# Four unsent blocks instead of two, eight tiles finished ahead of the third piece, and norms moved to ScalarE at the end of a routed kernel

### Which function is being tuned?

```python
def attn(x):
    bound = circ_conv(x, bind_key)
    d = sigmoid(decay)
    decay_matrix = where(causal, d ** max(diff, 0), 0)
    return x + gate * circ_corr(einsum('ts,bsd->btd', decay_matrix, bound), unbind_key)

def ffn(x):
    xt = x.reshape(-1, h)
    probs = softmax(xt @ router_w)
    top_p, top_i = top_k(probs, 2)
    out = 0
    for e in range(8):
        gate_e = sum(where(top_i == e, top_p, 0), axis=-1)
        out = out + gate_e[:, None] * (gelu(xt @ w1[e]) @ w2[e])
    return out

x = x + layernorm(attn(layernorm(x)))
x = x + layernorm(ffn(layernorm(x)))
```

### What does the change do?

Blocks 35 to 38 are no longer sent (two more than before). Two tiles, 14 and 15, get one-hot products: blocks 35 and 36 for both tiles, 37 and 38 for the last alone; the products of 35 and 36 stand between the w1 product of block 38 and the w2 product of block 37. The matrices lie in buffers that are free by then. VectorE finishes tiles 0 to 7 (roots by itself, norm, residual) ahead of its wait for the third piece, and takes the third piece after that. The roots of tiles 8 to 11 now come from GpSimd's power, as do those of 12 to 15 in two pairs rather than one pair and two single tiles; ScalarE applies the norm to tiles 8 to 13, with a shift that GpSimd computes, and VectorE adds the residual for these at the end. The last two tiles are stored together. The cuts hold declarations and a constant's size.

```diff
@@ -54,17 +54,26 @@
 
 
 
+KEPT_TILES = (TILES - 2, TILES - 1)
+SENT = blocks_before(KEPT_TILES[0])
+KEPT = tuple(range(SENT, BLOCKS))
 PIECES = ((0, 4), (4, 8), (8, 12), (12, 14), (14, 16))
-EARLY_PIECES = 3
-EARLY_TILES = PIECES[EARLY_PIECES - 1][1]
+EARLY_TILES = PIECES[1][1]
+ADDED_TILES = PIECES[2][1]
+DONE_AT = tuple(min(SENT, FIRSTS[2] + E if end <= 8 else blocks_before(end)) for _, end in PIECES)
+BACK = tuple(sorted(set(DONE_AT)))
 LAST_TILE = TILES - 1
-SENT = blocks_before(LAST_TILE)
-KEPT = tuple(range(SENT, BLOCKS))
-DONE_AT = tuple(SENT if end == TILES else FIRSTS[2] + E if end <= 8 else blocks_before(end) for _, end in PIECES)
-BACK = tuple(sorted(set(DONE_AT)))
-ROOTED = ((12, 14), (14, 15), (15, 16))
-STORED = PIECES[:EARLY_PIECES] + ROOTED
-assert blocks_before(12) >= FIRSTS[2] + E and len(KEPT) == 2
+BY_ACT = ((8, 12), (12, 14))
+assert blocks_before(12) >= FIRSTS[2] + E and SENT >= blocks_before(12) and KEPT_TILES[0] >= PIECES[-1][0]
+
+
+def kept_tiles(i):
+    return [t for t in KEPT_TILES if i < blocks_before(t + 1)]
+
+
+def kept_blocks(t):
+    return [i for i in KEPT if t in kept_tiles(i)]
+
 
 EVICT_ACT = tuple(range(0, 9)) + tuple(range(30, BLOCKS))
 EVICT_DVE = tuple(range(9, 30))
...
@@ -200,6 +210,10 @@
         seg_row = sb("seg_row", [P, LATE_SEGS])
         seg_past = sb("seg_past", [P, STEPS[2], LATE_SEGS])
         seg_times = sb("seg_times", [P, STEPS[2], LATE_SEGS])
+        sel_homes = [home[:].rearrange("p n s -> p (n s)")[:, K * P * n:K * P * (n + 1)]
+                     .rearrange("p (k d) -> p k d", k=K)
+                     for home in (seg_past, seg_times) for n in range(STEPS[2] * LATE_SEGS // (K * P))]
+        sel = dict(zip([(i, t) for i in KEPT for t in kept_tiles(i)], sel_homes))
         step_blk = sb("step_blk", [P, STEPS[2]])
         gone = [sb(f"gone{b}", [P, STEPS[b]]) for b in range(3)]
         block_expert = sb("block_expert", [P, BLOCKS], I32)
@@ -242,7 +256,8 @@
         mixw_ps = rank_bank[:, 0, E:2 * E]
         rank_ps = rank_bank[:, 0, 0:CHUNKS * E].rearrange("p (u e) -> p u e", e=E)
         total_ps = rank_bank[:, 0, CHUNKS * E:2 * CHUNKS * E].rearrange("p (u e) -> p u e", e=E)
-        sel_ps = (ret_ps[1][:, 1, 0:P], rank_bank[:, 0, 0:P])
+        sel_banks = {LAST_TILE: (ret_ps[1][:, 1, 0:P], rank_bank[:, 0, 0:P]),
+                     LAST_TILE - 1: (xt_ps[:, 0, 0:P], u_ps[:, 0, 0:P])}
         xgt_ps = (xt_ps[:, 0, :], u_ps[:, 0, :])
         up_ps = (u_ps[:, 1, :], ret_ps[0][:, 0, :])
         y_ps = (ret_ps[0][:, 1, :], ret_ps[1][:, 0, :])
...
@@ -383,8 +400,9 @@
             sp.wait_ge(pads_ready, 2)
             sp.dma_start(slots[SPARE_ROW:SPARE_ROW + SPARE * P, :].rearrange("(b p) c -> p b c", p=P),
                          pads[:, E:, :]).then_inc(spare_padded, 16)
-            sp.dma_start(returned[K * P * LAST_TILE:K * TOKENS, :].rearrange("(p k) d -> p k d", k=K),
-                         pads[:, 0:K, 0:D]).then_inc(cleared, 16)
+            part = K * len(KEPT_TILES)
+            sp.dma_start(returned[K * P * KEPT_TILES[0]:K * TOKENS, :].rearrange("(p k) d -> p k d", k=part),
+                         pads[:, 0:part, 0:D]).then_inc(cleared, 16)
 
             def wait_dispatched(i):
                 before = READY_TILES[i - 1] if i else 0
@@ -423,11 +441,11 @@
                     b = BACK.index(DONE_AT[i])
                     sp.wait_ge(y_sent[b], 16 * (BACK[b] - (BACK[b - 1] if b else 0)))
                 sp.dma_start(yk[:, first:end, :], back[:, first:end, :]).then_inc(yk_loaded[i], 16)
-            for i, (first, end) in list(enumerate(STORED))[EARLY_PIECES:]:
+            for i, (first, end) in list(enumerate(PIECES))[2:]:
                 sp.wait_ge(out_done, i + 1)
                 s, c = divmod(first, CHUNKS)
                 sp.dma_start(out_tiles[s][:, c:c + end - first, :], done[:, first:end, :]).then_inc(stored, 16)
-            sp.wait_ge(stored, 16 * len(STORED))
+            sp.wait_ge(stored, 16 * len(PIECES))
 
         @block.gpsimd
         def _(pool):
...
@@ -479,8 +497,9 @@
                 pool.wait_ge(aggr_done[n], end)
                 pool.tensor_scalar(ve[n][:, first:end], mv[n][:, first:end, 1], EPS, 1.0, ALU.add, ALU.mult) \
                     .then_inc(eps_added[n], 1)
-                if n == 2:
-                    pool.tensor_scalar(neg_mean[:], mv[n][:, first:end, 0], -1.0, 0.0, ALU.mult, ALU.add) \
+                if n == 2 or (first, end) in BY_ACT:
+                    to = neg_mean[:] if n == 2 else neg_mean3[:, first:end]
+                    pool.tensor_scalar(to, mv[n][:, first:end, 0], -1.0, 0.0, ALU.mult, ALU.add) \
                         .then_inc(eps_added[n], 1)
                     asked[n] += 1
                 asked[n] += 1
@@ -526,8 +545,12 @@
                     out_offset=bass.IndirectOffsetOnAxis(ap=xg[i][:, ADDR:ADDR + 1].bitcast(I32), axis=0),
                     in_=y[i][:], in_offset=None).then_inc(y_sent[[i < b for b in BACK].index(True)], 16)
 
-            for first, end in ROOTED:
+            for first, end in PIECES[2:]:
                 one_over_std(3, first, end)
+                if (first, end) in BY_ACT:
+                    pool.wait_ge(rstd_done[3], PIECES.index((first, end)) - 1)
+                    pool.tensor_tensor(out=shift4[:, first:end], in0=neg_mean3[:, first:end],
+                                       in1=rstd[3][:, first:end], op=ALU.mult).then_inc(shift4_done, 1)
 
         @block.scalar
         def _(act):
@@ -637,10 +660,16 @@
                     act.activation(x1[:, t, :], x1[:, t, :], ACT.Identity, bias=shift2[:, t:t + 1], scale=1.0) \
                         .then_inc(x1_fixed, 1)
             exps(SEQS - 1)
-            for i, (first, end) in enumerate(PIECES[:EARLY_PIECES]):
+            for i, (first, end) in enumerate(PIECES[:2]):
                 act.wait_ge(out_done, i + 1)
                 s, c = divmod(first, CHUNKS)
                 act.dma_start(out_tiles[s][:, c:c + end - first, :], done[:, first:end, :]).then_inc(stored, 16)
+            for i, (first, end) in enumerate(BY_ACT):
+                act.wait_ge(shift4_done, i + 1)
+                act.wait_ge(rstd_done[3], i + 1)
+                for t in range(first, end):
+                    act.activation(ffn[:, t, :], ff[:, t, :], ACT.Identity, bias=shift4[:, t:t + 1],
+                                   scale=rstd[3][:, t:t + 1]).then_inc(normed_by_act, 1)
 
         @block.tensor
         def _(pe):
@@ -779,6 +808,18 @@
             turn_rows(0)
             turn_rows(1)
             up(0)
+            def to_tokens(i):
+
+                pe.wait_ge(sel_done, KEPT.index(i) + 1)
+                wait_y(pe, i)
+                for t in kept_tiles(i):
+                    blocks = kept_blocks(t)
+                    for k in range(K):
+                        mm = pe.matmul(sel_banks[t][k], sel[i, t][:, k, :], y[i][:], start=i == blocks[0],
+                                       stop=i == blocks[-1])
+                    if i == blocks[-1]:
+                        mm.then_inc(sel_mm[t], 1)
+
             for i in range(BLOCKS):
                 if i == RANKED_AFTER:
                     ranks(3)
@@ -790,13 +831,12 @@
                     turn_rows(i + 2)
                 if i + 1 < BLOCKS:
                     up(i + 1)
+                if i == BLOCKS - 2:
+                    for kept in KEPT[:-2]:
+                        to_tokens(kept)
                 down(i, e)
-            pe.wait_ge(sel_done, len(KEPT))
-            for n, i in enumerate(KEPT):
-                wait_y(pe, i)
-                for k in range(K):
-                    mm = pe.matmul(sel_ps[k], sel[n][:, k, :], y[i][:], start=n == 0, stop=n == len(KEPT) - 1)
-            mm.then_inc(sel_mm, 1)
+            for i in KEPT[-2:]:
+                to_tokens(i)
 
         @block.vector
         def _(dve):
@@ -1184,11 +1224,13 @@
                 dve.tensor_scalar(y[i][:], y_ps[i % 2][:, 0:D], xg[i][:, GATE:GATE + 1], None, ALU.mult) \
                     .then_inc(y_by_dve, 1)
             assert fetched == BLOCKS
-            for n, i in enumerate(KEPT):
+            for i in KEPT:
                 dve.wait_ge(xg_loaded[i], 16)
-                dve.tensor_tensor(out=sel[n][:], in0=last_addr[:], op=ALU.is_equal,
-                                  in1=xg[i][:, ADDR:ADDR + 1].bitcast(I32).unsqueeze(2).broadcast_to([P, K, P])) \
-                    .then_inc(sel_done, 1)
+                for t in kept_tiles(i):
+                    one = dve.tensor_tensor(
+                        out=sel[i, t], in0=last_addr[:, t - KEPT_TILES[0], :, :], op=ALU.is_equal,
+                        in1=xg[i][:, ADDR:ADDR + 1].bitcast(I32).unsqueeze(2).broadcast_to([P, K, P]))
+                one.then_inc(sel_done, 1)
 
             def spread_back(first, end):
 
@@ -1220,20 +1262,19 @@
                     dve.wait_ge(yk_gated, c + 1)
```

(92 more changed lines are left out.)

### What did one profiled run look like?

The page is one execution under the profiler, slowest core; times in us unless marked ns, Lnnn a source line. Parts: engine busy times, 40 slices in busy tenths (PEclk is TensorE's granted clock), DMA queues, the critical chain, the costliest instruction groups (busy, mean ns, idle before and its releaser), DMA issues.

```text
span 141.2 us, 3649 instructions
## 1 busy us (share of the span) xinstructions
PE 115.2 (82%) x963; PEld 112.5 (80%) x963; DVE 88.5 (63%) x449; ACT 73.3 (52%) x192; POOL 85.8 (61%) x118
## 2 busy tenths in 40 slices
PE   6988579939957699999997997999999999992000
PEld 6978479839946599999997996999999999991000
DVE  1769496998999992609952617231631671899950
ACT  3035569801549985795546364555565556644000
POOL 6945731677778577277877878777764655530520
PEclk9999999986999779999999999999999999999855
DMA  2999980011113351164524516452118216147320
GB/s 26 272 373 407 381 239 0 0 57 61 40 61 93 95 132 62 39 141 112 167 68 108 133 56 155 113 137 73 60 56 278 79 37 186 42 111 200 97 76 0
DMA packets 19107, 17.04 MB, mean 121 GB/s; under 512 B 2368, under 2 KB 15936, under 8 KB 19088
## 3 DMA queue, kind: packets, MB, share of 16 engines
q1 hardware_dynamic: 14976, 11.33, 28.3%
q0 software_dynamic: 2240, 4.56, 9.8%
q10 hardware_dynamic: 1872, 0.92, 2.4%
HBM read 10.07 MB, written 6.73 MB: 119 GB/s over the span
## 4 chain that ended last, share of the span: by engine, by line
PE 48%; DVE 25%; DMA 4%; issue 4%; ACT 4%; DVEq 0%
PE ret_ps L772 20%; PE u_ps L760 11%; PE ret_ps L760 11%; DVE yk L1272 3%; DMA yk<-returned_dram 3%; DVE st L843 3%; PE ret_ps L683 2%; PE xt_ps L743 2%; DMA returned_dram<-y,xg 2%; DVE st L1197 1%; DVE mv L847 1%; PE u_ps L743 1%; DVE x L857 1%; PE u_ps L668 1%; ACT hid_t L613 1%
## 5 line engine op out<-in xcount | busy, mean ns | idle before, releaser
L524 POOL DMA_INDIRECT returned_dram<-y,xg x37 | 36.9, 996 | 18.0 <-issue 6.7
L772 PE MATMUL ret_ps<-w,hid_t 128*128 x312 | 41.4, 276 | 1.5 <-ACT hid_t L613 1.5
L504 POOL DMA_INDIRECT slots_dram<-rows,slot_of x32 | 31.6, 988 | 13.3 <-issue 8.2
L772 PEld LDWEIGHTS ret_ps<-w,hid_t 128*128 128x128 f32 x312 | 38.0, 192 | 1.9 <-issue 1.9
L760 PE MATMUL u_ps<-xg_t,w_now 128*128 128x128 f32 x160 | 22.2, 284 | 0.9 <-ACT xg_t L607 0.9
L1150 DVE COPY w_now<-w 128x512 f32 x30 | 12.3, 431 | 15.3 <-issue 12.4
L760 PEld LDWEIGHTS u_ps<-xg_t,w_now 128*128 128x128 f32 x160 | 20.3, 199 | 1.0 <-issue 1.0
L760 PE MATMUL ret_ps<-xg_t,w_now 128*128 128x128 f32 x152 | 20.8, 281 | 0.0
L760 PEld LDWEIGHTS ret_ps<-xg_t,w_now 128*128 128x128 f32 x152 | 19.1, 197 | 0.0
L613 ACT ACTIVATE hid_t<-u_ps 128x512 f32<-128x512 f32 x20 | 11.9, 596 | 10.9 <-PE u_ps L760 10.9
L613 ACT ACTIVATE hid_t<-ret_ps 128x512 f32<-128x512 f32 x19 | 11.3, 595 | 9.3 <-PE ret_ps L760 9.2
(11 more groups left out here) (177 smaller groups left out, 190.1 us busy)
## 6 DMA issues: line engine op xcount, KB each, us to landing
xg<-slots_dram SPq DMA_DIRECT2D x39, 65.0 KB, 2.2
w<-w_dram SPq DMA_DIRECT2D x1, 2048.0 KB, 10.4
yk<-returned_dram SPq DMA_DIRECT2D x3, 512.0 KB, 4.0
x<-x_dram SPq DMA_DIRECT2D x4, 256.0 KB, 5.7
out_dram<-x ACTq DMA_DIRECT2D x3, 256.0 KB, 3.8
returned_dram<-y,xg POOLq DMA_INDIRECT x37, 2.8
slots_dram<-pads SPq DMA_DIRECT2D x8, 65.0 KB
slots_dram<-rows,slot_of POOLq DMA_INDIRECT x32, 2.4
```

The costliest lines, as they stand in the source:

```text
L504: pool.indirect_dma_start(out=slots, out_offset=bass.IndirectOffsetOnAxis(ap=slot_of[:, t, k:k + 1], axis=0), in_=rows[:, t, k, :], in_off ...
L524: pool.indirect_dma_start(out=returned, out_offset=bass.IndirectOffsetOnAxis(ap=xg[i][:, ADDR:ADDR + 1].bitcast(I32), axis=0), in_=y[i][:] ...
L772: mm = pe.matmul(y_ps[i % 2][:, 0:D], hid_t[i % 2][:, c, :], w2[:, bass.ds(e, 1), c, :].rearrange("p a f -> p (a f)"), start=c == 0, stop= ...
```

### What were the times without the change?

| | before |
|---|---|
| median of 3 runs (us) | 143.54 (143.17 to 144.42) |
| the profiled execution (us) | 142.98 |
| its span in the trace (us) | 141.2 |
| VectorE busy, of the span | 88.5 us (63%) |
| TensorE busy | 115.2 us (82%) |
| last matmul starts in the stretch of | 127.58 us |
| last VectorE operation starts | 136.11 us |
| granted TensorE clock, mean | 0.947 |

### What did the forecast say?

VectorE's chain from the last gates to the last store bounds the end: delayed gates, two kept tiles, root, norm and residual reach 137.6 against 136.40 us, 1.2 later, stores adding 0.2 to 0.4; predicted 145.0 us, 143.8 to 145.9.

### Faster or slower?

Slower: a run takes 2.0% more time than it did.

| | before | changed |
|---|---|---|
| median of 6 runs (us) | 143.45 (143.17 to 144.42) | 147.18 (145.52 to 147.54) |
| ratio, 95% interval | | 1.0198 (1.0145 to 1.0252) |
| timed again side by side, medians (us) | 144.46 | 145.89 |
| ratio of that, 95% interval | | 1.0146 (1.0084 to 1.0208) |
| the profiled execution (us) | 142.98 | 146.07 |

The change made the kernel slower, by 1.5 to 2%. Executions of either kernel differ by up to some 2 us (143.12 to 145.06 in 31 later runs of the kernel before), and their traces differ in the number and place of the stretches in which TensorE runs at half clock ahead of 55 us, so only kernels timed side by side are compared by their medians, and two traces only where their clocks agree.

A forecast was written before the change was run, and what follows sets the result against it.

The forecast's parts named there:

- The products' price: TensorE, ahead of the last two w2 products: eight extra one-hot products push last eviction and exponentials by about 0.9 us.
- VectorE's chain behind the gates: VectorE, from gates at 129.65 us through two kept tiles, last pair's root (1.25 us), norm and residual, to 137.6 us.
- The stores: End of kernel: 512 KB of stores, all issued after 135.9 us, may add 0.2 to 0.4 us.
- The other side: Extra products fit TensorE's waits, exponentials do not slip, gates start at 128.8 us; end 0.3 us later, or earlier at 142.9.

The follow-up runs named there:

- the early additions: Kernel before plus only two tiles' token numbers, two tiles' rows cleared and an unused negated mean, ahead of 20 us: 145.31 us against 144.41, ratio 1.0016.

### Why was the prediction wrong?

The main cause of the slowdown is the place of the one-hot products of blocks 35 and 36. They stand on TensorE ahead of the w2 products of the last two blocks and hold those up for 1.79 us; the last evictions on ScalarE wait for the w2 products, the exponentials of the last gates stand behind the evictions on ScalarE, and everything that VectorE has left to do starts with these gates. With the products moved behind the last block and nothing else changed, VectorE's last end came 1.78 us earlier (137.27 us against 139.05) and the span fell from 143.8 to 142.0 us, between two traces with the same half-clock stretches; the kernel before has 136.40 and 141.2. So the place makes some 1.8 of the 2.65 us by which VectorE ends later, and 0.87 us stay. In the times it looks alike: that kernel took 145.39 us (143.36 to 145.90) beside 144.41 us (143.12 to 145.06) of the kernel before, and the changed kernel 145.89 us (145.37 to 147.53) beside 144.46 us.

The prediction had this mechanism, and it leaned to slower, but at 145.0 us (143.8 to 145.9) against a measured 147.18. The step that failed is a term of its sum, the delay by the products. Point by point:

- **The products' price: mis-sized, and the largest of the errors that the change itself explains.** The prediction put eight products at about 0.9 us, half of the 2.09 us that the trace gives for sixteen matmuls. But those sixteen records are eight products: two blocks of four w2 products each, and every f32 product is two matmul records (the page of the profile counts 312 records for 39 blocks of four products). The eight one-hot products are sixteen records and took 1.79 us. So the exponentials came 1.99 us later instead of the 0.9 forecast, of which 0.33 us had arisen earlier, and the gates 1.40 us later instead of the 0.3 forecast (the 0.6 us of VectorE's own work that used to stand ahead of the gates, and now does not, was right). With 1.79 us in place of 0.9 the sum would have given 145.9 us, about what the changed kernel took when timed beside the kernel before (145.89), though other terms were off too, one way and the other; it does not reach 147.18.
- **VectorE's chain behind the gates: right in kind, 0.3 us short.** The forecast was 7.95 us (129.65 to 137.6), the trace has 8.29, and 7.04 in the kernel before. A second kept tile costs 0.79 us (8.29 with two, 7.50 with one). The root of the last pair took 1.52 us from its statistics (136.97 to 138.49), not 1.25: GpSimd's little addition ahead of it lasted 0.55 us instead of 0.19.
- **The stores: no cost.** The prediction allowed 0.2 to 0.4 us for 512 KB of stores issued late. From VectorE's last end to the end of the span it is 4.74 us (139.56 to 144.3), against 4.8 before.
- **The other side: did not come.** The extra products did not fit into waits of TensorE: ScalarE's wait ahead of the eviction of block 37 grew from 0.30 us to 2.08.
- **What was not in the prediction at all: the clock in the first half.** In the profiled execution 0.85 us of the 3.1 us of span lay ahead of block 36's w2 products, with TensorE at half clock from 20 us on instead of from 31 us. The same kernel, profiled again, had the stretch at 31 us and was 0.33 us behind there, for which the prediction had no term either. That the first comparison gave 3.7 us in the medians (147.18 against 143.45) and the second 1.4 (145.89 against 144.46) is most likely the chance of which runs were drawn: four of the first six runs of the changed kernel, at 147.05 to 147.54 us, had a mean granted clock of 0.927 to 0.929, and the other two, at 145.52 and 146.07, one of 0.938 and 0.936; five of the first six of the kernel before took 143.54 us or less, where 19 of 31 later ones took 144.31 or more. The lowest and the highest runs of the second comparison differ by 2.2 and 2.4 us, and two traces with equal clocks by 2.6 us of span.

The 2.65 us by which VectorE ends later in these two traces divide so: 0.33 us earlier; 1.65 us of the last eviction from the products (1.98 less 0.33); minus about 0.6 us that VectorE's rearranged work gives back ahead of the gates; plus 1.25 us of the longer chain, 0.79 of it the second kept tile and 0.46 the residuals and the root's wait at the end. With only one tile kept (and the start of the kernel without the second tile's part), all the rest of the change in place, the kernel took 143.61 us beside 144.41 us (ratio 0.9962, 0.9913 to 1.0011): the rearranged tail alone neither gains nor loses anything that these runs show. What was meant to be freed, two sends on GpSimd and the wait for them, was not what the gates waited for.

What the 0.33 us arise from is left open. One negated mean that GpSimd computes early and nothing uses delays VectorE at 17 us by about 0.2 us (17.47 against 17.29), but without it the median moved only from 145.89 to 145.78 us. With all the early additions taken out or put behind the first 20 us, the lowest and highest of ten runs were 144.82 and 146.92 us, 0.55 and 0.62 below the changed kernel's, but not timed beside it. So the additions may cost some tenths, and whether they also bring stretches of half clock more often is not shown: with them alone in the kernel before, eight of ten runs took 144.73 us or more, where 10 of 31 did without.

### What carries over to other kernels?

Before work is put ahead of the last blocks of a pipeline, look for what is released by their end: here one small exponential behind the last eviction started the whole rest, so 1.79 us of work ahead of it went into the end in full (1.78 us), and the same work behind it lengthened nothing that the trace shows (VectorE's chain behind the gates took 8.29 us either way). Look also for why it stands there: these exponentials read nothing of the last blocks. Their input was written at 69.95 us in the kernel before, and only their place in ScalarE's program, with a table load of 1.28 us ahead of them, puts them behind the last eviction; what it would bring to move them forward no run here shows. When a duration is taken from a row, count what one operation of the source is in records (here two matmul records for an f32 product) before scaling it. And doing other work earlier on an engine gains only up to the next thing that this engine has to wait for: VectorE finished its early tiles, and then stood idle for 5.5 us.

### What did the hardware show that was not expected?

GpSimd's addition on two elements a partition took 0.19 us in the kernel before and 0.55 us in the traces with the new tail, where it runs beside VectorE's additions of two tensors in SBUF (in the first trace of the changed kernel 1.01 us from 136.89, the GpSimd operation at 137.06). Earlier in that trace, at 133.80 us, the same operation for the pair before took 0.19 us. The Trainium skill, page "SBUF — State Buffer", section "SBUF: two separate sides", says that VectorE and GpSimd share a pair of ports under an exclusive lock, which a VectorE operation with two SBUF inputs holds against a GpSimd operation that reads SBUF. The trace agrees in part: the small operation ends at 137.61 us, about when the first of the additions does (0.69 us for its size elsewhere in the trace, so 137.58), but if it had waited for that end and then taken its 0.19 us, it would have ended at about 137.77. No run here took the overlap away, so this is read from the rows and not tested.

The granted clock fell to half (1.2 of 2.4 GHz) behind idle stretches of TensorE, in each trace in two or three of the same three places, near 20, 32 and 44 to 50 us, and in two executions of the same kernel in different ones. In the kernel with only the early additions, three stretches and 145.39 us came together, while its lowest run was 143.19. The Trainium skill, page "TensorE: Matmul & The Clock Gate", section "What's actually happening", says that the gate judges TensorE's activity in windows that run free of the kernel's start. The two traces of the changed kernel agree: TensorE's idle time ahead of 20 us was alike in both, and only in the first did the clock fall there.

```profile
18.59 1.25 PE L697 MATMUL u_ps<-wide,xt 128*128 128x144 f32 x8 [2.63 <-ACT xt L567]
```

```profile
18.60 1.25 PE L697 MATMUL u_ps<-wide,xt 128*128 128x144 f32 x8 [2.64 <-ACT xt L567]
```
